# Products, half-precision parts and block turns for one row, or for both rows of a pair, in a fused Fourier and deformable convolution

## The chip, the cores and the metric

The kernel runs on one core of a Trainium2 chip. The metric is the device time of one launch in microseconds. Besides the times of plain runs there is one profiled execution, whose trace gives every instruction of the engines: TensorE (PE, its weight loads PEld), VectorE (DVE), ScalarE (ACT), GpSimd (POOL) and SyncE (SP), which issues the DMAs.

## The reference

Input: 8 images of 32 channels, 128 x 128, float32. Two layers, each with group normalisation per channel before it and a residual sum behind it. The first mixes 16 Fourier modes along each axis and adds a 1x1 mix. The second, which takes nearly all the time, is a modulated deformable 3x3 convolution: a plain 3x3 convolution yields for each pixel and each of nine taps an offset (dy, dx) and a mask, the image is sampled bilinearly at the nine shifted places, and the samples are weighed.

```python
om = lax.conv_general_dilated(x, w_om, ...) + b_om          # 27 maps: 9 x (dy, dx), 9 masks
mask = jax.nn.sigmoid(om[:, 2 * K2:])
ys = dy + ky + base_y ; xs = dx + kx + base_x
vals = jax.vmap(_bilinear_sample)(x, ys, xs) * mask[:, None]
out = jnp.einsum('bckhw,ock->bohw', vals, weight.reshape(Oc, -1, K2)) + bias
```

## The kernel before

**Work.** The images go in two groups of four (4 x 32 channels are the 128 partitions). After a prologue of some 250 us (statistics, Fourier terms, the normalised image written out with a margin) each group is walked in 64 pairs of rows, so there are 128 pairs. A bilinear weight at a shift s is a hat function, max(0, 1 - |offset - s|). For five shifts in y and five in x the weight of a tap is the product of two hats: 25 weights per tap and pixel.

**Rounds.** A pair has six rounds (ROUNDS = 3 tap rows ky x 2 image rows i; round r has ky = r // 2, i = r % 2). For a round, five links follow each other:

- *product* (GpSimd, L515): prod = hat in y times hat in x, 12 x 25 = 300 elements a partition;
- *high part*: prod as fp16, on ScalarE (L620) or VectorE (L777), which one by the table HIGH_ACT;
- *low part* (GpSimd, L524): prod minus the high part, as fp16, beside it in the tile halves;
- *turn* (VectorE, L763): halves transposed in blocks of 32 x 32, 384 columns of float32;
- *expansion* (TensorE, L994): 32 small fp16 products with selection matrices, which spread the weights into pE, four PSUM banks with one buffer. ScalarE copies one half of pE out (L626), VectorE the other (L782), each 768 elements.

prod, halves and the turned tile have two slots each.

**Steps.** The loop is a pipeline over pairs, written by hand: step N walks the rounds r = 0 to 5. Every engine has its own program of the same loop and executes it strictly in order; semaphores count finished instructions. In round r of a step, GpSimd makes the product of the round three ahead and the low part of the round two ahead, ScalarE or VectorE the high part of the round two ahead, VectorE turns the round one ahead, and TensorE expands round r. The expansion of a round waits for both copies of the round before.

In the same step TensorE also applies the weights of the pair before (L1015, into pV), transposes image strips (L1054), computes the offsets (L1027) and turns them (L1061), and runs the final convolution of a still earlier pair in round 4 (L1040). ScalarE copies out pV and the strips, and makes the sigmoid of the masks (L611, round 2), the absolute values (L630) and the hats (L634). VectorE subtracts the shifts from the offsets (L790, round 2, behind the sigmoid), copies one group of pV in round 3 (L801), and in round 4 adds bias and residual (L809, into outs, behind the convolution). GpSimd rearranges the strips (L531, round 0) and multiplies the hats by the masks (L539, round 1); the next sigmoid waits for the latter. SyncE loads rows and strips, stores the output and moves the samples (v) in 12 DMAs a step.

Of the kernel before, what the change touches and what calls it, by code (L numbers as in the profile page):

```python
# [7 lines left out]
fp16 = mybir.dt.float16  # L8
# [7 lines left out]
C = 32  # L16
# [5 lines left out]
KS = 3  # L22
# [19 lines left out]
RPX = RB * BLK  # L42
RW = QUADS * RPX
# [8 lines left out]
HIGH_ACT = (1, 0, 1, 0, 1, 0)  # L52
# [19 lines left out]
def high_count(act, n, rn):  # L72

    return n * sum(1 for a in HIGH_ACT if a == act) + sum(1 for a in HIGH_ACT[:rn + 1] if a == act)
# [5 lines left out]
def build(nc, g_count, x, wxr, wxi, wyr, wyi, mixt, mixb, womt, bom, wct, biasc,  # L80
          dft, inv, ident_d, perm, sel, cols, gtab, out):
    ctx = ExitStack()
    with ctx:
# [6 lines left out]
        def sem(name):  # L90
# [14 lines left out]
        sizes = [AW, AW, VW, VW, NT * P, NT * P, 2 * RPX, UW, 2 * UW, 2 * OMW]  # L105
# [5 lines left out]
        PH = areas[6].bitcast(fp16).rearrange("p (s n h) -> p s n h", s=2, h=2)  # L111
        U = areas[7].rearrange("p (i m k) -> p i m k", i=TILE_R, k=NSH)
        HT = areas[8].rearrange("p (s i m k) -> p s i m k", s=2, i=TILE_R, k=NSH)
# [5 lines left out]
        wsp = sb("wsp", [C, 4, C * MODES])  # L119
# [5 lines left out]
        v2 = sb("v2", [KS * C, IPG, KS, PX])  # L125
        bias_s = sb("bias_s", [P, 1])
# [22 lines left out]
        msk = sb("msk", [P, TILE_R, TAPS * IPG])  # L149
        reach = sb("reach", [P, TILE_R, 2 * TAPS * IPG])  # L150
        prod = sb("prod", [P, 2, RB, SQ])
        halves = sb("halves", [P, 2, RPX])
        half = halves[:, :, :].rearrange("p s n -> p (s n)").bitcast(fp16) \
            .rearrange("p (s m k h) -> p s m k h", s=2, m=RB, h=2)
# [177 lines left out]

        block = ctx.enter_context(nc.Block())
# [140 lines left out]
        def _(pool):  # L474
# [26 lines left out]
            def step(N, q, on, place):  # L501
                for r in range(ROUNDS):
                    ahead = rounds(on, N, q, r, 3)
                    if ahead:
                        n, qn, rn = ahead
                        i, ky = rn % TILE_R, rn // TILE_R
                        if rn == 0:
# [3 lines left out]
                        o = ky * RB  # L511
                        hy = HT[:, qn, i, o:o + RB, :].rearrange("p m (s o) -> p m s o", o=1)
                        hx = HT[:, qn, i, TAPS * IPG + o:TAPS * IPG + o + RB, :] \
                            .rearrange("p m (o s) -> p m o s", o=1)
                        nc.gpsimd.tensor_tensor(  # L515
                            prod[:, rn % 2, :, :].rearrange("p m (a b) -> p m a b", a=NSH),
                            hy.to_broadcast([P, RB, NSH, NSH]), hx.to_broadcast([P, RB, NSH, NSH]),
                            ALU.mult).then_inc(prod_done, 1)
                    ahead = rounds(on, N, q, r, 2)
                    if ahead:  # L520
                        n, qn, rn = ahead
                        pool.wait_ge((high_dve, high_act)[HIGH_ACT[rn]], high_count(HIGH_ACT[rn], n, rn))
                        pool.nop(nofuse=True)
                        nc.gpsimd.tensor_tensor(half[:, rn % 2, :, 0:SQ, 1], prod[:, rn % 2, :, :],  # L524
                                                half[:, rn % 2, :, 0:SQ, 0], ALU.subtract).then_inc(low_done, 1)
# [7 lines left out]
                    if on[0] and r == HATS_AT:  # L533
# [3 lines left out]
                        hy = HT[:, q, :, 0:TAPS * IPG, :]  # L537
                        m = msk[:, :, :].rearrange("p i (m o) -> p i m o", o=1)
                        nc.gpsimd.tensor_tensor(hy, hy, m.to_broadcast([P, TILE_R, TAPS * IPG, NSH]),  # L539
# [24 lines left out]
        def _(act):  # L564
# [34 lines left out]
            def step(N, q, on, place):  # L599
                for r in range(ROUNDS):  # L600
# [7 lines left out]
                    if on[-1] and r == SIG_AT:  # L608
# [3 lines left out]
                            msk[:, :, :],  # L612
                            pM[:, 0:PX].rearrange("p (i m) -> p i m", i=TILE_R)[:, :, 2 * TAPS * IPG:3 * TAPS * IPG],
                            ACT.Sigmoid).then_inc(msk_done, 1)
                    ahead = rounds(on, N, q, r, 2)
                    if ahead and HIGH_ACT[ahead[2]]:
                        n, qn, rn = ahead
                        act.wait_ge(prod_done, n * ROUNDS + rn + 1)
                        wait(act, pt_done, n * ROUNDS + rn - 1)
                        nc.scalar.activation(half[:, rn % 2, :, 0:SQ, 0], prod[:, rn % 2, :, :],  # L620
# [10 lines left out]
                    if on[-1] and r == RELU_AT:  # L631
                        act.wait_ge(abs_done, N + 2)
                        wait(act, prod_done, N * ROUNDS)
                        nc.scalar.activation(HT[:, 1 - q, :, :, :].rearrange("p i m k -> p (i m k)"), u, ACT.Relu,  # L634
# [26 lines left out]
        def _(dve):  # L661
# [97 lines left out]
            def turn(n, rn):  # L759

                dve.wait_ge(low_done, n * ROUNDS + (rn + 1))
                wait(dve, e_done, n * ROUNDS + (rn - 1))
                nc.vector.transpose(PT[:, rn % 2, :], halves[:, rn % 2, :]) \  # L763
                    .then_inc(pt_done, 1)

            def step(N, q, on, place):
                for r in range(ROUNDS):
                    ahead = rounds(on, N, q, r, 1)
                    if ahead:
                        n, qn, rn = ahead  # L770
                        turn(n, rn)
                    ahead = rounds(on, N, q, r, 2)
                    if ahead and not HIGH_ACT[ahead[2]]:
                        n, qn, rn = ahead
                        dve.wait_ge(prod_done, n * ROUNDS + rn + 1)
                        wait(dve, pt_done, n * ROUNDS + rn - 1)
                        nc.vector.tensor_copy(half[:, rn % 2, :, 0:SQ, 0], prod[:, rn % 2, :, :]).then_inc(high_dve, 1)  # L777
# [125 lines left out]
        def _(pe):  # L903
# [74 lines left out]
            def expand(n, rn):  # L978
# [190 lines left out]
```

## Time and profile before

| | us |
|---|---|
| median of 3 runs | 2147.44 (2115.53 to 2154.5) |
| the profiled execution | 2096.88 |
| its span, first to last instruction | 2095.1 |
| TensorE busy | 1848.6 (88%) |
| VectorE busy | 1657.5 (79%) |
| ScalarE busy | 1678.7 (80%) |
| GpSimd busy | 1445.6 (69%) |

In a timeline row the first number is the start from the span's beginning, the second the duration, both in us; in brackets stands for how long the engine had been idle before it, and which instruction's end released it. Instructions on one engine overlap by up to 0.1 us at their ends (0.2 us at the cast), so what an instruction holds its engine for is read from start to start. A busy TensorE is not TensorE at its peak: the ends of its products are modelled.

### The profile page before, as it was taken

Reading aid. Unit: us, or ns where it says so; the run is one execution under the profiler, and the core shown is the slowest. Engines: PE = TensorE matmul, PEld = TensorE weight load, DVE = VectorE, ACT = ScalarE, POOL = GpSimd, SP = SyncE. Lnnn points to the kernel's source line nnn. Section 1 sums busy time; section 2 is a strip of 40 time slices with the busy share of each in tenths; the row PEclk is TensorE's granted clock in tenths of the full one; section 3 lists DMA queues with packets and bytes.
Section 4 is the critical chain, followed back from the end, with each engine's and each line's share of the span. In section 5 each row is a group of like instructions: output and inputs, shape, how many; then the busy total and the mean of one; then the engine's idle time right before and its main releaser. Section 6 shows DMA issues by size and latency. Waiting matters only on the chain.

```text
span 2095.1 us, 126671 instructions
## 1 busy us (share of the span) xinstructions
PE 1848.6 (88%) x50113; PEld 1292.3 (62%) x50113; DVE 1657.5 (79%) x2702; ACT 1678.7 (80%) x3175; POOL 1445.6 (69%) x1869
## 2 busy tenths in 40 slices
PE   8674599999999998999998899999999999999994
PEld 3421366666666665666666666666666666666663
DVE  8486488888888886888887788888888888888882
ACT  5414588888888887888888788888888888888882
POOL 0164477777777776777777677777777777777771
PEclk9698699999999999999999999999999999999997
DMA  9058456666666665666666666666666666666663
GB/s 357 1 227 362 161 151 173 170 172 173 174 168 173 173 171 149 164 173 172 170 172 159 165 173 167 173 173 170 172 173 172 169 173 173 169 172 173 172 157 87
DMA packets 196550, 363.94 MB, mean 174 GB/s; under 512 B 39760, under 2 KB 122480, under 8 KB 192368
## 3 DMA queue, kind: packets, MB, share of 16 engines
q1 hardware_dynamic: 196464, 362.74, 62.4%
q8 instruction: 61, 1.00, 0.2%
q14 instruction: 25, 0.20, 0.0%
HBM read 159.38 MB, written 52.22 MB: 101 GB/s over the span
## 4 chain that ended last, share of the span: by engine, by line
PE 46%; DVE 16%; issue 12%; SPq 4%; POOL 4%; ACT 2%; DVEq 2%; DMA 1%; ACTq 0%; POOLq 0%
PE pV L1015 14%; PE pE L994 10%; DVE big L782 9%; PE pM L1040 9%; PE pM L1027 7%; SPq L431 4%; PE pR L1054 4%; DVE halves L777 3%; DVE big L763 2%; POOL halves L524 2%; POOL prod L515 2%; PE pM L1061 1%; DMA v<-big 1%; ACT halves L620 1%; DVE big L790 1%
## 5 line engine op out<-in xcount | busy, mean ns | idle before, releaser
L782 DVE COPY big<-pE 128x768 f32<-128x768 f32 x768 | 725.3, 944 | 197.0 <-PE pE L994 189.7
L524 POOL TENSOR_TENSOR halves<-prod,halves 128x300 f16<-128x300 f32 x768 | 604.8, 787 | 373.1 <-DVE halves L777 257.4
L626 ACT ACTIVATE big<-pE 128x768 f32<-128x768 f32 x768 | 635.0, 827 | 93.0 <-PE pE L994 92.4
L1015 PE MATMUL pV<-big 128*32 128x144 f32 x16384 | 665.6, 291 | 10.7 <-issue 6.6
L515 POOL TENSOR_TENSOR prod<-big 128x300 f32<-128x300 f32 x768 | 559.4, 728 | 75.6 <-POOL halves L524 6.5
L994 PEld LDWEIGHTS pE<-big,sel_s 32*128 32x128 f16 x24576 | 322.1, 92 | 324.4 <-issue 278.2
L994 PE MATMUL pE<-big,sel_s 32*128 32x64 f16 (+1 forms) x24576 | 408.8, 202 | 125.3 <-DVE big L782 106.1
L1015 PEld LDWEIGHTS pV<-big 128*32 128x32 f32 x16384 | 437.1, 109 | 59.5 <-issue 16.4
L763 DVE STREAM_TRANSPOSE big<-halves 128x384 f32<-128x384 f32 x768 | 438.9, 572 | 27.7 <-POOL halves L524 6.4
L640 ACT ACTIVATE big<-pV 128x432 f32<-128x432 f32 (+1 forms) x640 | 305.0, 476 | 43.5 <-PE pV L1015 17.6
L1054 PE MATMUL pR<-ident,strips 128*128 128x128 f32 x2048 | 336.5, 287 | 1.4 <-issue 1.4
L646 ACT ACTIVATE big<-pR 128x512 f32<-128x512 f32 x512 | 305.3, 596 | 23.5 <-PE pR L1054 3.9
L1054 PEld LDWEIGHTS pR<-ident,strips 128*128 128x128 f32 x2048 | 214.6, 140 | 116.2 <-issue 115.7
L1027 PE MATMUL pM<-big,wom 96*32 96x256 f32 x3072 | 195.2, 386 | 34.6 <-DMA big<-xh_scratch 33.3
L620 ACT ACTIVATE halves<-prod 128x300 f16<-128x300 f32 x384 | 224.6, 585 | 1.2 <-POOL prod L515 1.1
L1040 PE MATMUL pM<-v,wc 96*32 96x256 f32 x3072 | 200.1, 392 | 22.6 <-DMA v<-big 22.5
L777 DVE CAST halves<-prod 128x300 f16<-128x300 f32 x384 | 173.3, 451 | 0.0
L809 DVE SCALAR_TENSOR_TENSOR outs<-pM,bias_s,x1r 128x256 f32<-128x256 f32 x128 | 62.0, 484 | 117.5 <-PE pM L1040 117.5
L1027 PEld LDWEIGHTS pM<-big,wom 96*32 96x32 f32 x3072 | 101.2, 111 | 81.9 <-issue 37.6
L604 ACT ACTIVATE om_s<-pM,bom_s 128x256 f32<-128x256 f32 x128 | 60.7, 475 | 105.1 <-PE pM L1027 105.1
L1040 PEld LDWEIGHTS pM<-v,wc 96*32 96x32 f32 x3072 | 96.2, 110 | 79.1 <-DMA v<-big 26.9
L790 DVE TENSOR_TENSOR big<-pM,cols_s 128x720 f32<-128x720 f32 x128 | 114.9, 897 | 37.7 <-ACT msk L611 37.7
(81 smaller groups left out, 1328.6 us busy)
## 6 DMA issues: line engine op xcount, KB each, us to landing
v<-big SPq DMA_DIRECT2D x1536, 96.0 KB
win<-xh_scratch SPq DMA_DIRECT2D x128, 544.0 KB, 3.9
big<-xh_scratch SPq DMA_DIRECT2D x384, 136.0 KB, 2.6
big<-in_x SPq DMA_DIRECT2D x16, 1024.0 KB, 16.2
x_scratch<-big SPq DMA_DIRECT2D x16, 1024.0 KB, 3.9
x1r<-x_scratch SPq DMA_DIRECT2D x128, 128.0 KB, 2.1
out<-outs SPq DMA_DIRECT2D x128, 128.0 KB, 1.7
xh_scratch<-win SPq DMA_DIRECT2D x22, 544.0 KB, 2.9
```

The costliest lines, as they stand in the source:

```text
L515: nc.gpsimd.tensor_tensor(prod[:, rn % 2, :, :].rearrange("p m (a b) -> p m a b", a=NSH), hy.to_broadcast([P, RB, NSH, NSH]), hx.to_broadc ...
L524: nc.gpsimd.tensor_tensor(half[:, rn % 2, :, 0:SQ, 1], prod[:, rn % 2, :, :], half[:, rn % 2, :, 0:SQ, 0], ALU.subtract).then_inc(low_done, 1)
L626: nc.scalar.activation(*expanded(1 - q, r, 0), ACT.Copy).then_inc(e_act, 1)
L640: nc.scalar.activation(*evacuate(q, r), ACT.Copy).then_inc(v_act, 1)
L646: nc.scalar.activation(XT[1 - q][:, k * 512:(k + 1) * 512], pR[:, :], ACT.Copy).then_inc(xt_done, 1)
L763: nc.vector.transpose(PT[:, rn % 2, :], halves[:, rn % 2, :]) \
L782: nc.vector.tensor_copy(*expanded(1 - q, r, 1)).then_inc(e_dve, 1)
L994: last = mm(o, sel_s[part, (i + ky) * (KS + 1) + ox, :], rhs, start=(h == 0), stop=(h == 1))
L1015: last = mm(pV[r % 2][b * C:(b + 1) * C, o:o + TAPC], XT[q][:, t * P + b * C:t * P + (b + 1) * C], av[:, b * NT + t, :], start=True, stop= ...
L1027: last = mm(pM[b * C:(b + 1) * C, 0:PX], wom[:, kx, :], wino[0:KS * C, 1 - q, b, :, x0:x0 + W], start=(kx == 0), stop=(kx == KS - 1))
L1040: last = mm(pM[b * C:(b + 1) * C, PX:2 * PX] .rearrange("p (i t j) -> p t i j", i=TILE_R, t=NT), wc[:, kx, :], v2[:, b, :, :].rearrange("p ...
L1054: last = nc.tensor.transpose(pR[:, u * P:(u + 1) * P], strips[:, t:t + 2, :, :].rearrange("p s r x -> p (s r x)"), ident[:, :])
```

## The change

The five links work on both rows of a pair at once: product, high part, low part and turn are made for one ky and both values of i, three times a pair. A new function, groups, gives the group that is three, two or one rounds ahead, on every second round only. Product: rounds 1, 3, 5. High and low part: rounds 0, 2, 4. Turn: rounds 1, 3, 5. The expansion stays at six a pair. The table HIGH_ACT now has three entries: ky 0 and 2 on ScalarE, ky 1 on VectorE. The tiles prod, halves and the turned tile double; to make room, wsp (weights of the prologue) shares memory with v2. The hats and masks are stored in the order ky, i.

```diff
-HIGH_ACT = (1, 0, 1, 0, 1, 0)
+HIGH_ACT = (1, 0, 1)
...
+        def groups(on, N, q, r, ahead):
+            if (r + ahead) % TILE_R:
+                return None
+            found = rounds(on, N, q, r, ahead)
+            return found and (found[0], found[1], found[2] // TILE_R, (found[1] + found[2] // TILE_R) % 2)
...
# GpSimd
-                    ahead = rounds(on, N, q, r, 3)
+                    ahead = groups(on, N, q, r, 3)
...
-                        wait(pool, low_done, n * ROUNDS + rn - 1)
+                        wait(pool, low_done, n * KS + ky - 1)
...
-                            hy.to_broadcast([P, RB, NSH, NSH]), hx.to_broadcast([P, RB, NSH, NSH]),
+                            hy.to_broadcast([P, SRB, NSH, NSH]), hx.to_broadcast([P, SRB, NSH, NSH]),
...
-                    ahead = rounds(on, N, q, r, 2)
+                    ahead = groups(on, N, q, r, 2)
...
# ScalarE
-                    ahead = rounds(on, N, q, r, 2)
+                    ahead = groups(on, N, q, r, 2)
                     if ahead and HIGH_ACT[ahead[2]]:
...
-                        nc.scalar.activation(half[:, rn % 2, :, 0:SQ, 0], prod[:, rn % 2, :, :],
+                        nc.scalar.activation(half[:, slot, :, 0:SQ, 0], prod[:, slot, :, :],
                                              ACT.Copy).then_inc(high_act, 1)
...
# VectorE
-            def turn(n, rn):
-                dve.wait_ge(low_done, n * ROUNDS + (rn + 1))
-                wait(dve, e_done, n * ROUNDS + (rn - 1))
-                nc.vector.transpose(PT[:, rn % 2, :], halves[:, rn % 2, :]) \
+            def turn(n, ky, slot):
+                dve.wait_ge(low_done, n * KS + (ky + 1))
+                wait(dve, e_done, n * ROUNDS + (TILE_R * ky - TILE_R))
+                nc.vector.transpose(PT[:, slot, :], halves[:, slot, :]) \
                     .then_inc(pt_done, 1)
...
-                    ahead = rounds(on, N, q, r, 1)
+                    ahead = groups(on, N, q, r, 1)
...
# TensorE
-            def expand(n, rn):
-                pe.wait_ge(pt_done, n * ROUNDS + (rn + 1))
+            def expand(n, qn, rn):
+                pe.wait_ge(pt_done, n * KS + (rn // TILE_R + 1))
...
-                        src = PH[part, rn % 2, :, h].rearrange("p (b m) -> p b m", b=IPG)
+                        src = PH[part, (qn + ky) % 2, i, :, h].rearrange("p (b m) -> p b m", b=IPG)
```

VectorE's order from the subtract of round 2 to the first copy of round 5's pE, in a step of the kernel before. The turns are the STREAM_TRANSPOSE rows, the high parts the CAST rows, the copies out of pE the rows with big<-pE.

```order
L790 TENSOR_TENSOR big<-pM,cols_s 128x720
L763 STREAM_TRANSPOSE big<-halves 128x384
L777 CAST halves<-prod 128x12x25
L782 COPY big<-pE 128x2x64x6
L801 COPY big<-pV 128x3x3x48
L763 STREAM_TRANSPOSE big<-halves 128x384
L782 COPY big<-pE 128x2x64x6
L795 TENSOR_TENSOR reach<-big,reach 128x144
L809 SCALAR_TENSOR_TENSOR outs<-pM,bias_s,x1r 128x256
L763 STREAM_TRANSPOSE big<-halves 128x384
L777 CAST halves<-prod 128x12x25
L782 COPY big<-pE 128x2x64x6
```

The same stretch of VectorE in the changed kernel (its line numbers are about ten higher).

```order
L800 TENSOR_TENSOR big<-pM,cols_s 128x720
L773 STREAM_TRANSPOSE big<-halves 128x768
L792 COPY big<-pE 128x2x64x6
L811 COPY big<-pV 128x3x3x48
L792 COPY big<-pE 128x2x64x6
L805 TENSOR_TENSOR reach<-big,reach 128x144
L819 SCALAR_TENSOR_TENSOR outs<-pM,bias_s,x1r 128x256
L773 STREAM_TRANSPOSE big<-halves 128x768
L792 COPY big<-pE 128x2x64x6
```

In rounds 3 and 5 a turn of 768 columns stands between the release and the copy where a turn of 384 and a cast stood; round 4 has no turn, and the one cast of a step lies in round 0, outside this stretch.

GpSimd's order from the strips of round 0 on, in the kernel before: products are prod<-big, low parts halves<-prod,halves, the product of hats and masks big<-big,msk.

```order
L531 COPY strips<-win 128x8x17x8
L515 TENSOR_TENSOR prod<-big 128x300
L524 TENSOR_TENSOR halves<-prod,halves 128x12x25
L539 TENSOR_TENSOR big<-big,msk 128x2x180
L515 TENSOR_TENSOR prod<-big 128x300
L524 TENSOR_TENSOR halves<-prod,halves 128x12x25
L515 TENSOR_TENSOR prod<-big 128x300
L524 TENSOR_TENSOR halves<-prod,halves 128x12x25
```

The same place in the changed kernel.

```order
L537 COPY strips<-win 128x8x17x8
L521 TENSOR_TENSOR prod<-big 128x600
L545 TENSOR_TENSOR big<-big,msk 128x360
L530 TENSOR_TENSOR halves<-prod,halves 128x24x25
L521 TENSOR_TENSOR prod<-big 128x600
L530 TENSOR_TENSOR halves<-prod,halves 128x24x25
```

Before, a low part belongs to the round before the product that stands ahead of it; now a low part belongs to the product directly ahead of it (with the product of hats and masks between them once a step).

## Rows read from the trace of the kernel before

**Rows 1.** Busy us (count) of PE, PEld, DVE, ACT, POOL; then PEclk, DMA share, GB/s.
```profile
300.00:2000.00 1700.00, 1573.85 (x46313) 1145.95 (x46317) 1404.10 (x2268) 1479.86 (x2628) 1281.75 (x1672) 1.00 0.64 170
```

**Rows 2.** Waits from 300 to 2000: us in total, times, longest.
```profile
PE pE L994 <- DVE big L782: 97.0, 171, 0.8
```

**Rows 3.** Timeline of one step, TensorE: start, duration; expansions of rounds 0, 3, 4, 0.
```profile
1009.75 0.53 PE L994 MATMUL pE<-big,sel_s 32*128 32x64 f16 x32 [0.73 <-DVE big L782]
...
1016.68 0.53 PE L994 MATMUL pE<-big,sel_s 32*128 32x64 f16 x32
...
1018.89 0.53 PE L994 MATMUL pE<-big,sel_s 32*128 32x64 f16 x32 [0.22 <-DVE big L782]
...
1023.82 0.53 PE L994 MATMUL pE<-big,sel_s 32*128 32x64 f16 x32 [0.75 <-DVE big L782]
```

**Rows 4.** Timeline of the same step, VectorE, around rounds 3 and 5.
```profile
1016.29 0.90 DVE L790 TENSOR_TENSOR big<-pM,cols_s 128x720 f32<-128x720 f32 x1
...
1017.11 0.57 DVE L763 STREAM_TRANSPOSE big<-halves 128x384 f32<-128x384 f32 x1
...
1017.60 0.32 DVE L777 CAST halves<-prod 128x300 f16<-128x300 f32 x1
1017.81 0.94 DVE L782 COPY big<-pE 128x768 f32<-128x768 f32 x1
...
1021.64 0.48 DVE L809 SCALAR_TENSOR_TENSOR outs<-pM,bias_s,x1r 128x256 f32<-128x256 f32 x1 [0.73 <-PE pM L1040]
...
1022.04 0.57 DVE L763 STREAM_TRANSPOSE big<-halves 128x384 f32<-128x384 f32 x1
...
1022.53 0.33 DVE L777 CAST halves<-prod 128x300 f16<-128x300 f32 x1
...
1022.73 0.94 DVE L782 COPY big<-pE 128x768 f32<-128x768 f32 x1
```

**Rows 5.** Timeline of the same step, ScalarE and GpSimd, around round 2.
```profile
1014.91 0.23 ACT L611 ACTIVATE msk<-pM 128x72 f32<-128x72 f32 x1
1015.02 0.60 ACT L620 ACTIVATE halves<-prod 128x300 f16<-128x300 f32 x1
...
1015.44 0.84 ACT L626 ACTIVATE big<-pE 128x768 f32<-128x768 f32 x1
1015.76 0.79 POOL L524 TENSOR_TENSOR halves<-prod,halves 128x300 f16<-128x300 f32 x1 [0.47 <-ACT halves L620]
```

**Rows 6.** Groups by line over the span: busy us, mean ns | idle before.
```profile
L763 DVE STREAM_TRANSPOSE big<-halves 128x384 f32<-128x384 f32 x768 | 438.9, 572 | 27.7 <-POOL halves L524 6.4
L782 DVE COPY big<-pE 128x768 f32<-128x768 f32 x768 | 725.3, 944 | 197.0 <-PE pE L994 189.7
L801 DVE COPY big<-pV 128x432 f32<-128x432 f32 x128 | 75.9, 593 | 4.4 <-PE pV L1015 4.4
L620 ACT ACTIVATE halves<-prod 128x300 f16<-128x300 f32 x384 | 224.6, 585 | 1.2 <-POOL prod L515 1.1
L626 ACT ACTIVATE big<-pE 128x768 f32<-128x768 f32 x768 | 635.0, 827 | 93.0 <-PE pE L994 92.4
L646 ACT ACTIVATE big<-pR 128x512 f32<-128x512 f32 x512 | 305.3, 596 | 23.5 <-PE pR L1054 3.9
L515 POOL TENSOR_TENSOR prod<-big 128x300 f32<-128x300 f32 x768 | 559.4, 728 | 75.6 <-POOL halves L524 6.5
L524 POOL TENSOR_TENSOR halves<-prod,halves 128x300 f16<-128x300 f32 x768 | 604.8, 787 | 373.1 <-DVE halves L777 257.4 <-ACT halves L620 115.6
L539 POOL TENSOR_TENSOR big<-big,msk 128x360 f32<-128x360 f32 x128 | 105.0, 820 | 41.2 <-ACT big L634 41.2
L484 POOL TENSOR_TENSOR x1r<-xx 128x512 f32<-128x512 f32 x32 | 33.2, 1039 | 12.1 <-DVE big L743 12.1
L531 POOL COPY strips<-win 128x1088 f32<-128x1088 f32 x128 | 139.5, 1090 | 0.0
```

More of the change, by code:

```diff
@@ L69, in v_count, with high_count @@
     return sum(1 for a in V_ACT[:gi] if a == act)
-def high_count(act, n, rn):
-    return n * sum(1 for a in HIGH_ACT if a == act) + sum(1 for a in HIGH_ACT[:rn + 1] if a == act)
+def high_count(act, n, ky):
+    return n * sum(1 for a in HIGH_ACT if a == act) + sum(1 for a in HIGH_ACT[:ky + 1] if a == act)
 VN = [v_count(0, len(VGROUPS)), v_count(1, len(VGROUPS))]
@@ L104, in build @@
         OMW = IPG * TILE_R * PADC
-        sizes = [AW, AW, VW, VW, NT * P, NT * P, 2 * RPX, UW, 2 * UW, 2 * OMW]
+        sizes = [AW, AW, VW, VW, NT * P, NT * P, 2 * SPX, UW, 2 * UW, 2 * OMW]
         big = sb("big", [P, max(2 * HW, sum(sizes))])
@@ L520, in step @@
                     if ahead:
-                        n, qn, rn = ahead
-                        pool.wait_ge((high_dve, high_act)[HIGH_ACT[rn]], high_count(HIGH_ACT[rn], n, rn))
+                        n, qn, ky, slot = ahead
+                        pool.wait_ge((high_dve, high_act)[HIGH_ACT[ky]], high_count(HIGH_ACT[ky], n, ky))
                         pool.nop(nofuse=True)
-                        nc.gpsimd.tensor_tensor(half[:, rn % 2, :, 0:SQ, 1], prod[:, rn % 2, :, :],
-                                                half[:, rn % 2, :, 0:SQ, 0], ALU.subtract).then_inc(low_done, 1)
+                        nc.gpsimd.tensor_tensor(half[:, slot, :, 0:SQ, 1], prod[:, slot, :, :],
+                                                half[:, slot, :, 0:SQ, 0], ALU.subtract).then_inc(low_done, 1)
@@ L767, in step @@
                 for r in range(ROUNDS):
-                    ahead = rounds(on, N, q, r, 1)
+                    ahead = groups(on, N, q, r, 1)
                     if ahead:
-                        n, qn, rn = ahead
-                        turn(n, rn)
-                    ahead = rounds(on, N, q, r, 2)
+                        n, qn, ky, slot = ahead
+                        turn(n, ky, slot)
+                    ahead = groups(on, N, q, r, 2)
                     if ahead and not HIGH_ACT[ahead[2]]:
[L774 to L777, printed above, removed]
+                        n, qn, ky, slot = ahead
+                        dve.wait_ge(prod_done, n * KS + ky + 1)
+                        wait(dve, pt_done, n * KS + ky - 1)
+                        nc.vector.tensor_copy(half[:, slot, :, 0:SQ, 0], prod[:, slot, :, :]).then_inc(high_dve, 1)
                     if on[1]:
```

55 lines of the change are left out of this document (29 added, 26 removed).

## The prediction

> **What bounds the kernel now.** I read the engines' busy time in the long middle stretch first, then the sum of the waits, then one step row by row. In the 1700 us from 300 on TensorE is busy 1573.85 us, 92.6%, at a granted clock of 1.00 (its upper level, 2.4 GHz); VectorE, ScalarE and GpSimd follow with 83%, 87% and 75% [rows 1]. So TensorE is nearly the bound, and none of the other three is one by its total. The step examined lasts 14.07 us: its first expansion starts at 1009.75, that of the next step at 1023.82 [rows 3]. TensorE's 7.4% of idle time is 1.04 us of such a step, and its own work some 13.0 us.
>
> The idle time has an address. The expansion (L994) waits for VectorE's copy out of pE (L782) 171 times, 97.0 us in all [rows 2], that is 0.8 us a step over 120 steps (1700 / 14.07). In the step shown these are two stalls: 0.22 us ahead of round 4 (1018.89) and 0.75 us ahead of round 0 (1023.82) [rows 3]. pE has one buffer, so an expansion starts only when both halves of the one before have been copied out. The copies are late because VectorE works in order. At round 3: the subtract of the offsets, turn, cast, then the copy at 1017.81. At round 5: the sum into outs (released by the convolution), turn at 1022.04, cast at 1022.53, copy at 1022.73 [rows 4]. What stands between such a release and the copy is what TensorE waits for. A microsecond saved on VectorE elsewhere is worth nothing.
>
> **The change, part by part.** The counts halve and the sizes double. Prices are estimates from rows of before, with the ends that nothing here excludes: no extra time for the second row (below), and twice the time (above).
>
> *Turn (L763).* 572 ns for 384 columns [rows 6]; it holds VectorE for 0.49 us, from its start to the cast's, at both places [rows 4]. VectorE's copies of 768 and 432 elements differ by 351 ns [rows 6], 1.045 ns an element; 384 more are 0.40 us. New hold: 0.89 us (ends 0.49 and 1.06).
>
> *Casts.* VectorE makes one cast a step instead of three, now in round 0, behind the copy of round 5 and ahead of that of round 0. The casts of rounds 3 and 5, which stood between turn and copy, are gone; each held VectorE 0.20 to 0.21 us [rows 4]. The remaining cast is covered by the expansion of round 0, which must end before the next copy can start; without that cover it would cost some 0.4 us.
>
> *High part on ScalarE (L620).* 585 ns for 300 elements. ScalarE's copies of 768 and 512 elements give 0.90 ns an element (231 ns over 256) and a fixed 134 ns [rows 6]. By these 300 elements would take 404 ns, so 181 ns come from its own pattern. If those don't grow, 600 elements take 0.86 us; if they double, 1.04. I take 0.95 (ends 0.585 and 1.17).
>
> *Low part on GpSimd (L524).* 787 ns for 300. GpSimd's two-input operations of 360 and 512 elements take 820 and 1039 ns [rows 6], 1.44 ns an element; 300 more are 0.43 us, so 1.22 (ends 0.787 and 1.574). The product (L515, 728 ns) becomes 1.16 the same way. Its place changes too: before, the next product ran between a product and its low part, while the high part was made; now product, high and low of one group follow each other and GpSimd waits out the high part. Its loop is then 3 x (1.16 + 1.22 + two hand-overs of 0.14) + two high parts of 0.95 + a cast of at most 0.66 (twice its record at round 5) + 1.09 for strips, or 11.6 us, with the product by masks hidden behind a high part. That is below 14.07, so the products cost nothing while a high part is not late through them.
>
> Now the path.
>
> *Round 5 to round 0.* Release by outs as before. Turn and cast held VectorE 0.69 us, from 1022.04 to 1022.73 [rows 4]; the double turn holds it 0.89. The copy, and the expansion behind it, are **0.20 us later**. What would be late next, the low part, has had a whole round.
>
> *Round 3 to round 4.* The high part starts behind the sigmoid at 1015.02, and the low part followed its end by 0.14 us at 1015.76 [rows 5]. The sigmoid hangs on TensorE's own program, so this start does not move against TensorE. It also waits for the product by masks of the pair before: that would end at 1022.73 + 0.20 + 0.86 + 0.41 (cast) + 0.14 + 1.22 + 1.09 (strips) + 1.16 + 0.82 = 1028.63, and the next sigmoid is due at 1014.91 + 14.07 + 0.20 = 1029.18 [rows 4 to 6], so 0.5 us are left. In a group the turn stands one round ahead of its first expansion, as before, but that round must now take a double high and a double low part: 1015.02 + 0.95 + 0.14 + 1.22 = 1017.33, and 0.05 for the hand-over make 1017.38, where the turn started at 1017.11 behind the subtract [rows 4]. With 0.89 for the turn the copy starts at 1018.27, not 1017.81: **0.46 us later**. Behind it on VectorE wait the copy of pV in the same round and then round 4's; TensorE waits for the first.
>
> *Round 2 to round 3.* ScalarE's copy of round 2 (L626, 0.84 us) started at 1015.44 behind the high part [rows 5]. With the high part 0.37 longer it ends at 1016.65, and 0.14 more let the expansion of round 3 go at 1016.79 instead of 1016.68 [rows 3]: **0.11 us later**.
>
> Round 1's turn comes under the long TensorE work of round 0 and gates nothing. DMAs, TensorE's products and all evacuations keep number and size; the loads of v get more room, not less.
>
> A late expansion delays convolution, outs and the next sigmoid with it, so the three add: 0.77 us a step, times 128 pairs, is 98.6 us. The pipeline fills once through a longer chain, (0.43 + 0.37 + 0.43 + 0.40), 1.6 us. Against the profiled execution: 2096.88 + 100 = 2197. That execution is 2.4% below the median of the three runs shown, 2147.44 (2115.53 to 2154.5); on the median the sum is **2247 us**, which I give.
>
> The Trainium skill speaks against me. Its page "VectorE: DVE Perf Modes", section "The TRN2 errata", says that VectorE and ScalarE operations that read SBUF pay a fixed cost per instruction, so that large tiles should replace many small ones. By that alone the change saves three fixed costs of the turn and three of the high part in each step. The rows agree that there is such a cost (0.49 us of hold for 384 columns, of which 0.40 go by the element), but the saving of it lies where VectorE waits anyway, and what remains on the path is the element time of a second row.
>
> **The rivals.**
>
> *Faster: the second row is nearly free.* The rule of the Trainium skill's page "VectorE: DVE Perf Modes", taken to its end, is this case. If turn, high and low took as long doubled as single (their lower ends), the turn of round 3 would start at 1017.11, bounded by the subtract, and both copies would come 0.20 us earlier by the casts that went: -0.40 a step, -51 us, 2096 us. The point at which it decides is the turn's hold: under 0.69 us, the present turn plus cast, the round-5 stall shrinks. Against it speaks that VectorE's two copies show a full element time. No gain can pass TensorE's 1.04 us a step.
>
> *No change: only the turn grows as forecast, or its price is half.* With high at 0.86 and low at 1.02 or less the turn of round 3 is bounded by the subtract again: 1015.02 + 0.86 + 0.14 + 1.02 + 0.05 = 1017.09. What remains is 0.20 + 0.20 + 0.02, 54 us, 2201, the edge of slower. With a turn hold of 0.79 as well it is 0.22 a step, 28 us, 2175.
>
> *Much slower: the time doubles with the size.* High 1.17, low 1.574, hold 1.06: the turn starts at 1017.95 and the copy at 1019.01, 1.20 later; round 5 gives 0.37, round 2 0.33. That is 1.90 a step, 243 us, 2391. For it speaks only that high's 181 ns are unexplained; against it all slopes above.
>
> **How the numbers follow.** The chain forecast holds 0.65, with 0.40 to 1.15 us a step, 2199 to 2295, as its own range. No change holds 0.2, the gain 0.07, the much slower end 0.08. The range 2155 to 2315 leaves out the gain, the lower part of no change and the far end. Two per cent, 43 us, is about what a measurement of this kernel can tell from no change (its three runs spread by 1.8%): faster 0.07, within 0.20, slower 0.73.
>
> **What would show it.** Right: the turn at 0.97 us, high near 0.95, low near 1.22; in round 3 the turn waiting for the low part with VectorE idle before it; TensorE's wait for VectorE's copy up from 0.8 to about 1.5 us a step, at rounds 4 and 0; VectorE's busy total lower all the same. Wrong: a turn under 0.8, a low part under 1.0, or TensorE's waits unchanged while the step shortens; or a stall at another round, which would mean that I have missed what follows GpSimd's lost overlap.

## The result, and the profile after

| | before | after |
|---|---|---|
| median of 10 runs, us | 2136.94 (2089.64 to 2186.55) | 2339.04 (2328.7 to 2349.61) |
| span of the profiled execution, us | 2095.1 | 2337.0 |
| mean granted clock of TensorE | 0.970 | 0.946 |

The ratio is 1.112 (95% interval 1.105 to 1.120). The ratios of this document leave out runs more than 1.5% above the fastest of their kernel, the medians take all runs; by the medians it is 1.095. The kernel became slower, as forecast, but by 202 us where 100 were forecast, and the time lies above the range. The profile says in its first rows that something besides the steps has changed. From the page of the kernel after: busy time, TensorE's clock in 40 slices, and the queue that brings instructions (packets, MB, share).

```profile
PE 1911.3 (82%) x50113; PEld 1322.3 (57%) x50113; DVE 1630.2 (70%) x2062; ACT 1694.2 (72%) x3047; POOL 1309.1 (56%) x1101
...
PEclk9796899999999899998999999999999999999997
...
q8 instruction: 170, 2.79, 0.6%
```

The same row of before has 61 packets. The two halves of the span differ too, though the loops of both image groups have the same code. Busy us (count) of PE, PEld, DVE, ACT and POOL, then clock, DMA share and GB/s, in a stretch of the first loop and one of the second:

```profile
300.00:1100.00 800.00, 646.81 (x17663) 459.12 (x17664) 524.85 (x637) 569.93 (x955) 439.54 (x365) 0.93 0.54 141
1300.00:2000.00 700.00, 615.63 (x17980) 446.53 (x17980) 537.18 (x651) 579.22 (x975) 448.36 (x371) 1.00 0.61 161
```

TensorE executes 22.1 products a microsecond in the first stretch (17663 / 800) and 25.7 in the second (17980 / 700); before, it was 27.2 over both [rows 1]. So the second loop carries one loss, and the first loop a further one. The queue of instructions, from the view of the DMA in the same two stretches, agrees: 98 packets and 23.

```profile
q8 instruction: 98, 1.61, 1.0%
...
q8 instruction: 23, 0.38, 0.2%
```

The 23 come before 1415 us, with the steps written out between the two loops and the start of the second. From then on the second loop shows none up to 2000 us.

**A step of the second loop.** TensorE's expansions from round 0 to the next round 0: start, duration, in brackets the idle time ahead and its releaser.

```profile
1702.76 0.53 PE L1004 MATMUL pE<-big,sel_s 32*128 32x64 f16 x32 [0.94 <-DVE big L792]
...
1707.82 0.53 PE L1004 MATMUL pE<-big,sel_s 32*128 32x64 f16 x32
...
1709.76 0.53 PE L1004 MATMUL pE<-big,sel_s 32*128 32x64 f16 x32
...
1712.58 0.53 PE L1004 MATMUL pE<-big,sel_s 32*128 32x64 f16 x32 [0.83 <-DVE big L792]
...
1717.72 0.53 PE L1004 MATMUL pE<-big,sel_s 32*128 32x64 f16 x32 [0.94 <-DVE big L792]
```

The step lasts 14.96 us against 14.07, and 0.80 of the 0.89 us stand at the two places named ahead: round 4 now waits 0.83 us instead of 0.22, round 0 0.94 instead of 0.75 [rows 3]. The same step on the other engines:

```profile
1706.80 0.81 POOL L545 TENSOR_TENSOR big<-big,msk 128x360 f32<-128x360 f32 x1
...
1707.97 0.23 ACT L617 ACTIVATE msk<-pM 128x72 f32<-128x72 f32 x1
1708.08 0.98 ACT L627 ACTIVATE halves<-prod 128x600 f16<-128x600 f32 x1
...
1709.20 1.38 POOL L530 TENSOR_TENSOR halves<-prod,halves 128x600 f16<-128x600 f32 x1 [1.59 <-ACT halves L627]
1709.28 0.90 DVE L800 TENSOR_TENSOR big<-pM,cols_s 128x720 f32<-128x720 f32 x1
...
1710.61 0.98 DVE L773 STREAM_TRANSPOSE big<-halves 128x768 f32<-128x768 f32 x1 [0.44 <-POOL halves L530]
...
1711.52 0.92 DVE L792 COPY big<-pE 128x768 f32<-128x768 f32 x1
...
1714.04 1.05 DVE L805 TENSOR_TENSOR reach<-big,reach 128x144 f32<-128x144 f32 x1
...
1715.36 0.48 DVE L819 SCALAR_TENSOR_TENSOR outs<-pM,bias_s,x1r 128x256 f32<-128x256 f32 x1 [0.27 <-PE pM L1050]
...
1715.76 0.97 DVE L773 STREAM_TRANSPOSE big<-halves 128x768 f32<-128x768 f32 x1
...
1716.66 0.92 DVE L792 COPY big<-pE 128x768 f32<-128x768 f32 x1
```

This is the forecast chain of round 3, link by link: sigmoid, high part (0.98), low part (1.38), VectorE idle for 0.44 us, turn, copy. The turn holds VectorE from 1710.61 to 1711.52, 0.91 us. At round 5 the sum into outs releases turn and copy, which come 0.40 and 1.30 us behind it.

**A stall of the first loop.** TensorE again, earlier in the span, from an expansion of round 5 (1008.77) to the next of round 0 (1015.20) and what follows it:

```profile
1008.77 0.53 PE L1004 MATMUL pE<-big,sel_s 32*128 32x64 f16 x32
...
1015.20 0.83 PE L1004 MATMUL pE<-big,sel_s 32*128 32x64 f16 x32 [4.69 <-issue]
...
1018.42 1.67 PE L1025 MATMUL pV<-big 128*32 128x144 f32 x24 [2.39 <-issue]
...
1019.85 2.52 PE L1037 MATMUL pM<-big,wom 96*32 96x256 f32 x24
```

Ahead of 1015.20 TensorE has done nothing for 4.69 us, and for another 2.39 a little later, and "issue" says that it waits for nothing that the profile shows. ScalarE and VectorE run dry behind it (5.01 and 4.45 us of idle time ahead of their next copies of pE); GpSimd works on until 1016.23. Then TensorE's products run long: the 24 of pV take 1.67 us where they take 0.94 elsewhere in this window, those of the offsets 2.52 where a step without a stall has 1.49. That is the clock's lower level (1.2 of 2.4 GHz) after the idle time: the granted clock is 0.50 from 1015.20 to 1018.40, 0.54 from there to 1022.30, then 1.00 again. The first loop's mean of 0.93 has such stretches in it. Measured from one expansion of round 5 to the next, 13 steps of this execution last over 19 us (mean 23.98), all in the first loop, every fourth step but for one distance of six. The loop's body is a turn of two steps, so it is every second turn. In the second loop no step does so; from 1450 to 2000 us their mean is 15.03.

### The profile page after: what moved, and what is told of

Same layout as the page of the kernel before. It is cut to its first block, busy times and chain, and to the rows that moved or that the text cites. A ratio compares the mean times of both kernels' runs of the same rounds, so it can differ in the third digit from the quotient of the medians.

```text
span 2337.0 us, 124063 instructions
## 1 busy us (share of the span) xinstructions
PE 1911.3 (82%) x50113; PEld 1322.3 (57%) x50113; DVE 1630.2 (70%) x2062; ACT 1694.2 (72%) x3047; POOL 1309.1 (56%) x1101
## 4 chain that ended last, share of the span: by engine, by line
PE 57%; issue 15%; DVE 14%; ACT 6%; SPq 3%; DMA 2%; DVEq 2%; POOL 1%; ACTq 0%; POOLq 0%
PE pV L1025 21%; PE pE L1004 13%; DVE big L792 10%; PE pM L1037 8%; PE pM L1050 8%; PE pR L1064 5%; SPq L440 2%; ACT prod L579 2%; DVE big L753 2%; ACT big L633 2%; PE pM L1071 1%; ACT halves L627 1%; DMA xh_scratch<-win 1%; DMA v<-big 1%; POOL halves L530 1%
## 5 line engine op out<-in xcount | busy, mean ns | idle before, releaser
L530 POOL TENSOR_TENSOR halves<-prod,halves 128x600 f16<-128x600 f32 x384 | 534.6, 1392 | 826.2 <-ACT halves L627 574.1
L1025 PE MATMUL pV<-big 128*32 128x144 f32 x16384 | 690.7, 296 | 57.2 <-issue 51.1
L1004 PE MATMUL pE<-big,sel_s 32*128 32x64 f16 (+1 forms) x24576 | 420.2, 204 | 264.4 <-DVE big L792 196.7
L1025 PEld LDWEIGHTS pV<-big 128*32 128x32 f32 x16384 | 448.7, 111 | 118.9 <-issue 72.5
L521 POOL TENSOR_TENSOR prod<-big 128x600 f32<-128x600 f32 x384 | 490.0, 1276 | 0.1
L773 DVE STREAM_TRANSPOSE big<-halves 128x768 f32<-128x768 f32 x384 | 374.2, 974 | 90.3 <-POOL halves L530 88.7
L627 ACT ACTIVATE halves<-prod 128x600 f16<-128x600 f32 x256 | 254.1, 993 | 0.0
L1037 PE MATMUL pM<-big,wom 96*32 96x256 f32 x3072 | 212.9, 413 | 34.6 <-DMA big<-xh_scratch 33.2
L537 POOL COPY strips<-win 128x1088 f32<-128x1088 f32 x128 | 139.5, 1090 | 0.0
L805 DVE TENSOR_TENSOR reach<-big,reach 128x144 f32<-128x144 f32 x128 | 133.1, 1040 | 1.7 <-ACT big L637 1.7
```

What stands on the lines that cost most here:

```text
L521: nc.gpsimd.tensor_tensor(prod[:, slot, :, :].rearrange("p m (a b) -> p m a b", a=NSH), hy.to_broadcast([P, SRB, NSH, NSH]), hx.to_broadca ...
L530: nc.gpsimd.tensor_tensor(half[:, slot, :, 0:SQ, 1], prod[:, slot, :, :], half[:, slot, :, 0:SQ, 0], ALU.subtract).then_inc(low_done, 1)
L773: nc.vector.transpose(PT[:, slot, :], halves[:, slot, :]) \
L1004: last = mm(o, sel_s[part, (i + ky) * (KS + 1) + ox, :], rhs, start=(h == 0), stop=(h == 1))
L1025: last = mm(pV[r % 2][b * C:(b + 1) * C, o:o + TAPC], XT[q][:, t * P + b * C:t * P + (b + 1) * C], av[:, b * NT + t, :], start=True, stop= ...
L1037: last = mm(pM[b * C:(b + 1) * C, 0:PX], wom[:, kx, :], wino[0:KS * C, 1 - q, b, :, x0:x0 + W], start=(kx == 0), stop=(kx == KS - 1))
```

## The experiments

**Which part is the steps, which the stall.** The theory after this reading: TensorE's instructions for the first loop are loaded again in every second turn, because its program has become longer. The change adds no product to it, but seven register instructions to the two-step body (32 to 39, counted in the two programs; a turn goes from 1616 to 1623 instructions in the traces): waits on pt_done now count n*KS, while the others on TensorE count n*ROUNDS, so the targets are worked out apart. If the place in the instruction memory is what matters, moving the loop must remove the stall and leave the rest. The edit of e1_shift160, on the kernel after, puts 40 products of one element (160 instructions, no part of the kernel's work) at the start of TensorE's program, once, behind its first wait:

```diff
             pe.wait_ge(ident_ld, 16)
+            for _ in range(40):   # 12 in e3_shift48; on before: 4 in e2_before_shift16, 40 in e5_before_shift160
+                mm(pR[0:1, 0:1], ident[:, 0:1], ident[:, 0:1], start=True, stop=True)
```

> The changed kernel with 40 tiny products (160 TensorE instructions) put at the start of TensorE's program, which do no work of the kernel and only move its loops to later places in the code. Theory A: TensorE's loop of the first group is loaded again from memory at every second turn, since the seven register instructions that the change adds to its body push it over a border of the code's blocks; moved by 160 it fits, the code transfers in the first half and the 22 to 25 us steps go, all 128 steps take about 15.0 us as in the second half, and the profiled span falls from 2337 to about 2215 (0.97 us x 128 over before's 2095 is 2219). Rival B: the slow first half has nothing to do with the code's place (transfers, the first group's data, the order of work); the span stays at 2337 within 10 us. The Trainium skill, page Runtime: NRT & Kernel Launch, section Instruction fetch mechanics, states that instruction memory is refilled in blocks and that a taken branch to a block that is not held stalls; this is what A rests on.

Measured: 2204.23 us (2202.48 to 2209.99), 1.042 times before (1.031 to 1.052); span 2208.2. 160 more instructions took 135 us off the median of after. The first stretch has lost its difference, and the page counts 53 packets of instructions in the whole run. The 170 of after are 117 more, nine for each of its 13 stalls. The stretch:

```profile
300.00:1100.00 800.00, 703.58 (x20664) 511.93 (x20665) 617.54 (x747) 663.58 (x1117) 514.86 (x426) 1.00 0.60 161
```

A step lasts 15.03 us in this stretch and 15.06 from 1300 to 2000, and none over 19.

**The same on the kernel before.** If it is the code's place and not the changed schedule, the kernel before must be able to fall into the same stall. e2_before_shift16 adds 16 instructions to it.

> The kernel before with 4 tiny products (16 TensorE instructions) at the start of TensorE's program, nothing else. Theory A: its loop of the first group fits with fewer than seven instructions to spare (the changed kernel has seven more and does not fit), so moved by 16 it does not fit either: code transfers and steps of 22 us and more come in the first half, and the span grows from 2095 by about 110 to 135 us, 2205 to 2230. Rival B: no effect, 2095 within 10 us.

Measured: 2223.32 us (2220.99 to 2244.18), 1.050 times before (1.040 to 1.061). 14 steps, all in the first loop, last over 19 us (mean 22.95); the steps of the second last 14.09, against 14.08 before. Its first stretch:

```profile
300.00:1100.00 800.00, 673.80 (x18636) 475.20 (x18632) 560.39 (x914) 594.20 (x1057) 515.43 (x673) 0.93 0.56 147
```

Sixteen instructions that do nothing cost the kernel before 96 us between the medians on the same chip (2223.32 - 2127.55). VectorE, ScalarE and GpSimd have the same work in both.

**Further in.** e3_shift48 moves the changed kernel by 48, less than the 160 that cured it.

> The changed kernel with 12 tiny products (48 instructions) at the start of TensorE's program. Theory A, by the instructions counted between the two loops: now neither group's loop fits; code transfers in both halves, and the span is about 2215 + 2 x 120 = 2455. Rival B: 2337 within 10 us.

Measured in one run: 2584.25 us, span 2582.3. 41 steps last over 19 us (mean 23.42): in the first loop every second step with one left out, so nearly every turn, and in the second every fourth. The page counts 422 packets of instructions, 369 above the 53, again nine for each stall. Both stretches have lost speed and clock:

```profile
300.00:1100.00 800.00, 599.15 (x16070) 420.47 (x16062) 477.10 (x581) 517.20 (x869) 400.93 (x333) 0.90 0.50 130
1300.00:2000.00 700.00, 571.38 (x15775) 404.19 (x15776) 470.99 (x571) 509.71 (x853) 393.55 (x326) 0.94 0.54 142
```

The second loop stalls as expected; the first does so twice as often as I had allowed for. The price of one stall comes out alike three times: (2337.0 - 2208.2) / 13 = 9.9 us, (2231.8 - 2086.0) / 14 = 10.4 against the moved kernel of the next run, and (2582.3 - 2208.2) / 41 = 9.1.

**A base without stalls.** e5_before_shift160 moves the kernel before by 160.

> The kernel before, with 40 tiny products (160 instructions) at the start of TensorE's program, as e1_shift160 has them. Theory A: the runs of before spread from 2099 to 2150 us because its first loop fits with next to nothing to spare and is loaded again now and then (its profiled run shows one such step, 22.3 us); moved by 160 it never is. Then the span is about 2085 (one stall of 8 to 9 us less than 2095), the runs lie within 10 us of each other, and e1_shift160 over this kernel gives the price of the schedule alone, about 1.058. Rival: the spread of before comes from elsewhere (its runs spread as much here), and the median stays near 2127.

Measured: 2087.38 us, 0.9875 of before (0.983 to 0.992). Its six runs lie between 2083.18 and 2088.04, while 17 runs of before next to them lie between 2084.55 and 2156.79. The profiled execution of before has one step of 22.30 us, that of the moved kernel none, and its first stretch runs at the full clock:

```profile
300.00:1100.00 800.00, 746.71 (x22056) 544.63 (x22048) 668.25 (x1081) 703.75 (x1252) 609.87 (x796) 1.00 0.65 172
```

So the kernel before already stood at the border, and its median here carries some 34 us that the move takes away (2121.13 - 2087.38). What the change itself costs is read between the moved kernels: 2204.23 / 2087.38 = 1.056, or 2208.2 - 2086.0 = 122.2 us between the profiled spans, 0.95 us a step. The two come from different chips, on which the kernel before has medians of 2127.55 (e1 to e4) and 2121.13 (e5 to e8). The rest of the runs take the moved kernel of e1 apart.

**The high part of round 2 on VectorE.** If round 4's wait comes from the longer chain high, low, turn, an earlier high part must shorten it. e4_dve_high gives the last group's high part to VectorE.

```diff
-HIGH_ACT = (1, 0, 1)
+HIGH_ACT = (1, 0, 0)
```

> As e1_shift160, and the high part of ky = 2 is made on VectorE instead of ScalarE (HIGH_ACT 1, 0, 0): VectorE idles 1.4 us ahead of the copy of round 2 and its cast takes 0.53 us, where ScalarE's took 0.98 behind the sigmoid. Theory (the low part of ky = 2 is late for the turn of round 3): the low part starts over 1 us earlier, the turn of round 3 is bounded by the subtract, the wait ahead of round 4 falls from 0.83 to about 0.4 us, the 0.2 us ahead of round 3 goes, and the step falls from 15.0 to about 14.4 us: 75 us less than e1_shift160, about 2140. Rival: the turn's own length is what counts in round 3 and the low part is early enough: the wait ahead of round 4 falls by less than 0.1 us, and the span stays within 25 us of e1_shift160.

Measured: 2142.24 us (2139.72 to 2144.31), span 2137.8, 70 us below e1; the step is 14.49.

```profile
1601.91 1.07 DVE L787 CAST halves<-prod 128x600 f16<-128x600 f32 x1
...
1603.12 1.40 POOL L530 TENSOR_TENSOR halves<-prod,halves 128x600 f16<-128x600 f32 x1 [0.55 <-DVE halves L787]
...
1604.26 0.90 DVE L800 TENSOR_TENSOR big<-pM,cols_s 128x720 f32<-128x720 f32 x1
...
1605.08 0.97 DVE L773 STREAM_TRANSPOSE big<-halves 128x768 f32<-128x768 f32 x1
...
1605.97 0.92 DVE L792 COPY big<-pE 128x768 f32<-128x768 f32 x1
...
1607.03 0.53 PE L1006 MATMUL pE<-big,sel_s 32*128 32x64 f16 x32 [0.33 <-DVE big L792]
...
1612.23 0.53 PE L1006 MATMUL pE<-big,sel_s 32*128 32x64 f16 x32 [0.99 <-DVE big L792]
```

The turn now starts behind the subtract with no idle time, and round 4 waits 0.33 us, not 0.83. The cast did not become the 0.53 us expected: beside GpSimd's product by masks (1601.75 to 1602.56) it takes 1.07, about what ScalarE took. What helps is that it ends 1.28 us ahead of the subtract's start, where the high part of after ends 0.22 ahead. Round 0 keeps its wait (0.99, 0.94 in after): nothing was taken from the turn there.

**The turn split again.** e6_split_turn leaves products, high and low parts in pairs and makes the turn six times, one row each, as before.

```diff
-            def turn(n, ky, slot):
-                dve.wait_ge(low_done, n * KS + (ky + 1))
-                wait(dve, e_done, n * ROUNDS + (TILE_R * ky - TILE_R))
-                nc.vector.transpose(PT[:, slot, :], halves[:, slot, :]) \
+            def turn(n, qn, rn):
+                i, ky = rn % TILE_R, rn // TILE_R
+                slot, cut = (qn + ky) % 2, slice(i * RPX, (i + 1) * RPX)
+                dve.wait_ge(low_done, n * KS + (ky + 1))
+                wait(dve, e_done, n * ROUNDS + (rn - 3))
+                nc.vector.transpose(PT[:, slot, cut], halves[:, slot, cut]) \
                     .then_inc(pt_done, 1)
...
-                    ahead = groups(on, N, q, r, 1)
+                    ahead = rounds(on, N, q, r, 1)
```

> As e1_shift160, but the turn is undone: it is made again for one row at a time, 384 columns, a round ahead of its expansion, six a pair; product, high and low part stay doubled. Theory: the turn's element time for the second row, 0.40 us, leaves the path at round 5 and at round 3; the step falls from 15.0 to about 14.25 us, the span from 2208 to about 2106. Rival: at round 3 the low part's lateness is the whole of it, and the shorter turn helps at round 5 alone: 0.4 us a step, 2157. Rival: the turns count nothing: 2208 within 15 us.

Measured: 2131.58 us (2129.32 to 2134.89), 1.014 times before (1.011 to 1.018); span 2127.0, 81 us below e1. More instructions, less time. It is 21 us more than I expected, and the rows show why:

```profile
1604.32 0.53 PE L1006 MATMUL pE<-big,sel_s 32*128 32x64 f16 x32 [0.56 <-DVE big L792]
...
1609.75 0.23 ACT L617 ACTIVATE msk<-pM 128x72 f32<-128x72 f32 x1 [0.17 <-POOL big L545]
...
1611.63 0.54 PE L1006 MATMUL pE<-big,sel_s 32*128 32x64 f16 x32 [0.32 <-issue]
...
1614.00 0.53 PE L1006 MATMUL pE<-big,sel_s 32*128 32x64 f16 x32 [0.38 <-DVE big L792]
```

Round 0 waits 0.56 us (0.94 after), round 4 0.38 (0.83), but the sigmoid now waits 0.17 us for GpSimd's product by masks. High part and copy of round 2 follow it on ScalarE; that copy ends at 1611.53, and round 3, which needs it, idles for 0.32. In a shorter step GpSimd's serial order is no longer covered.

**Both.** e7_split_dve is e6_split_turn with HIGH_ACT = (1, 0, 0).

> As e6_split_turn, and the high part of ky = 2 on VectorE as in e4_dve_high. Theory: the two causes add, since one is the turn's length at rounds 3 and 5 and the other the time at which round 3's turn may start: 14.5 us (e4_dve_high) less up to 0.8 is 13.7 us a step, a span near 2040, below the kernel before. Rival: with the low part early the turn of round 3 is bounded by the subtract, and another wait, the products or TensorE's 13.0 us, takes over at 14.0 us: 2080.

Measured: 2060.84 us (2058.64 to 2064.0), 0.975 of before (0.969 to 0.982); span 2060.2, step 13.86, halfway between the theory's 13.7 us (2040) and the rival's 14.0 (2080). So a kernel with product, high and low part in pairs can be faster than the moved kernel before, 2087.38. As its high parts also lie on other engines than those of before, this is not the price of pairing alone.

**The pairs kept, everything earlier.** Last, all four links in pairs, but placed one round earlier, so that turns lie ahead of the releases. e8_early, on e1_shift160:

```diff
-HIGH_ACT = (1, 0, 1)
+HIGH_ACT = (0, 1, 0)
...
# GpSimd, product
-                    ahead = groups(on, N, q, r, 3)
+                    ahead = groups(on, N, q, r, 4)
...
# GpSimd low part, ScalarE and VectorE high part: three places
-                    ahead = groups(on, N, q, r, 2)
+                    ahead = groups(on, N, q, r, 3)
...
# VectorE, turn
-                    ahead = groups(on, N, q, r, 1)
+                    ahead = groups(on, N, q, r, 2)
```

> As e1_shift160 (double turns), but product, high part, low part and turn are all made one round earlier, so that the turns stand in rounds 0, 2 and 4 and none stands between outs or the subtract's release and the copies of rounds 5 and 3; high parts of ky 0 and 2 on VectorE, ky 1 on ScalarE. Theory: what costs is the place of the turn in VectorE's order, not its total; with the turns away from rounds 3 and 5 both waits of TensorE shrink, the step is about 13.7 us and the span about 2040. Rival: the long turn and cast only move the lateness to the copies of rounds 2 and 4, and the span is no better than e4_dve_high, 2138.

Measured: 2020.84 us (2020.01 to 2022.13), 0.957 of before (0.951 to 0.963), and 0.968 of the moved kernel before on the same chip (2020.84 / 2087.38). Span 2018.1, step 13.51. It is the fastest of all.

```profile
1602.23 0.40 DVE L805 TENSOR_TENSOR reach<-big,reach 128x144 f32<-128x144 f32 x1
...
1602.63 0.48 DVE L819 SCALAR_TENSOR_TENSOR outs<-pM,bias_s,x1r 128x256 f32<-128x256 f32 x1
...
1603.04 0.96 DVE L792 COPY big<-pE 128x768 f32<-128x768 f32 x1
...
1604.14 0.53 PE L1006 MATMUL pE<-big,sel_s 32*128 32x64 f16 x32
...
1613.34 0.53 PE L1006 MATMUL pE<-big,sel_s 32*128 32x64 f16 x32
...
1613.97 0.98 DVE L773 STREAM_TRANSPOSE big<-halves 128x768 f32<-128x768 f32 x1 [0.32 <-PE pE L1006]
```

Behind the sum into outs comes the copy at once, 0.41 us after it, and no expansion waits 0.15 us or more for VectorE. The turn takes its 0.98 us behind the copies, where it now waits for TensorE. How TensorE's wait for the copy went, from the view of the waits between 1300 and 2000 (us in total, times, longest), kernel by kernel: e5 (before, moved), e1 (after, moved), e4, e6, e7; e8 has no such row.

```profile
PE pE L996 <- DVE big L782: 43.1, 75, 0.8
```

```profile
PE pE L1006 <- DVE big L792: 82.2, 93, 0.9
```

```profile
PE pE L1006 <- DVE big L792: 62.7, 97, 1.0
```

```profile
PE pE L1006 <- DVE big L792: 46.2, 97, 0.6
```

```profile
PE pE L1006 <- DVE big L792: 36.4, 51, 0.7
```

## Why the prediction was wrong, point by point

**The bound: right.** TensorE is nearly the bound, and what it waits for is VectorE's copy. e8 takes that wait away, with the same amount of work in pairs, and gains 183 us over e1 (2204.23 - 2020.84, on two chips). Besides the place of the four links e8 changes the engine of each high part, so the 183 us belong to both.

**The turn: right.** 0.974 us a record, a hold of 0.91 (0.89 forecast). From the page of after, groups by line (busy us, mean ns of one | idle time ahead, and what ended most of it):

```profile
L530 POOL TENSOR_TENSOR halves<-prod,halves 128x600 f16<-128x600 f32 x384 | 534.6, 1392 | 826.2 <-ACT halves L627 574.1
...
L521 POOL TENSOR_TENSOR prod<-big 128x600 f32<-128x600 f32 x384 | 490.0, 1276 | 0.1
L773 DVE STREAM_TRANSPOSE big<-halves 128x768 f32<-128x768 f32 x384 | 374.2, 974 | 90.3 <-POOL halves L530 88.7
...
L627 ACT ACTIVATE halves<-prod 128x600 f16<-128x600 f32 x256 | 254.1, 993 | 0.0
```

**High, low and product: close, and too small.** The high part takes 0.99 (0.95 forecast). The low part takes 1.39 where I took 1.22, the product 1.28 where I took 1.16: 300 more elements cost 605 and 548 ns, 2.0 and 1.8 ns an element, not the 1.44 read from other two-input operations [rows 6]. This is a mis-sized term: 0.17 us more on round 3's path.

**Round 5 to round 0: right.** The wait goes from 0.75 to 0.94, +0.19 (0.20 forecast). e6 undoes the turn alone and gets it back.

**Round 3 to round 4: the mechanism right, the size short.** The wait goes from 0.22 to 0.83, +0.61 (0.46 forecast); the low part's 0.17 is about that difference. e4 makes the high part earlier and takes half a microsecond off.

**Round 2 to round 3: did not come.** 0.11 us forecast; the distance between these expansions went from 1.92 to 1.94 us. ScalarE's copy did come later, 0.79 us behind the start of the high part (1708.08 to 1708.87) where it had been 0.42 [rows 5], as forecast. Before, it had ended 0.40 us ahead of the expansion [rows 3, 5], as TensorE has other work between the two (pV and strips). Now it ends at 1709.71 and the expansion starts 0.05 us behind it: the 0.14 us taken for this hand-over was too much.

**The sum of the schedule: near.** 0.77 us a step forecast; 0.89 in the step shown, 0.95 between the moved kernels' spans: 122 us for 98.6. The much slower rival's figure, 2391, lies closer to the time than mine, but its mechanism, times that double with the size, is not what happened: high part, turn and product rose by factors of 1.70, 1.70 and 1.75, the low part by 1.77. The rival that the second row is nearly free, for which I had named the Trainium skill's page "VectorE: DVE Perf Modes" (section "The TRN2 errata"), falls too: a turn of 768 columns takes 974 ns and one of 384 takes 572, so 402 ns of the 572 go by the element. In e8, where these larger operations lie away from the release, they don't hold up TensorE.

**GpSimd's cover: thinner than forecast.** I left 0.5 us between the product by masks and the sigmoid; it is 0.36 (1707.61 to 1707.97), and in e6, with a shorter step, it is gone.

**The step that failed** is the sentence "DMAs, TensorE's products and all evacuations keep number and size", by which TensorE's own time stayed as it was: a term put at nothing. The sentence is true, and it is not all that TensorE executes. The waits' targets are instructions as well, and in the kernel after TensorE's loop is loaded again while it runs, which costs 135 us (2339.04 - 2204.23). That its place in the code decides is shown by e1, e2, e3 and e5, which move the loop and change no work. That the seven new instructions brought it there is argued: TensorE's two programs differ in length by these seven in each loop alone, and 16 instructions ahead of the loop do the same to the kernel before, but no run takes the seven out by themselves. I had read from the diff that a wait counts n*KS instead of n*ROUNDS, priced the wait and not the code. The row that could have warned me was on the page of before, 61 packets of instructions, together with a spread of 1.8% in three runs: I used the spread only to say what can be measured, and did not ask where it comes from.

**The 202 us, added up.** The schedule costs 117 us (2204.23 - 2087.38) and the reloads of after 135; from this go the some 50 us by which the median of before lies above its moved kernel (2136.94 - 2087.38). My base, the median of before, held such a share too. With 117 for my 100 the same sum would have ended near 2264 (2147.44 + 117), inside the range; the reloads carried the time out of it.

**Left open.** Why the loop reloads in every second turn of after and in nearly every turn of e3's first loop was not settled; the border was not searched beyond 0, 16, 48 and 160 added instructions, and 48 made it worse before 160 made it better. Nor was it tried to keep the code short by counting pt_done in the same unit as the others. The kernel before, with its links for one row, was not tried one round earlier either: that the early place makes e8 faster than e1 is likely from the rows, but how much of its gain over the kernel before comes from pairs, how much from the place and how much from the engines of the high parts is not shown.

## What to carry to other kernels

Before a change to a long hand-written loop is priced, count every instruction of its body on the engine with the longest program, those for waits' targets included, and look at the packets of the instruction queue and at idle time put down to "issue"; dummy instructions ahead of the loop, in more than one number, tell a loss by code from a loss by schedule. Where an engine works in order, an operation between a release and the copy that others wait for costs its whole element time, however much it saves in total: make it before the release (e8) or keep it small (e6). Compare schedules only between kernels that are both free of reloads.

## What the runs showed of the hardware that I had not expected

**Code that is loaded again inside a loop.** A stall takes 4.69 and 2.39 us of idle time in the step shown, some 10 us with what follows it, and it comes with instruction packets of 16.4 KB (1.61 MB in 98). Sixteen instructions far from the loop bring it into the kernel before, 160 take it out of the kernel after. The Trainium skill, page "Runtime: NRT & Kernel Launch", section "Instruction fetch mechanics", states that instruction memory is refilled in blocks of 16 KiB, 256 instructions, and that a taken branch whose target is not in the current window of two pages has to wait until the target's page is fetched. The packets' size agrees, and so does the place of the stalls: each of the 13 of after, 4.0 to 4.7 us of idle time, lies ahead of an expansion of round 0, with which the loop's body begins. Taken by the letter, a body of 1616 to 1623 instructions would wait at every turn; here it did so at none (e1, e5), at every second (after, e2) or at nearly every one (first loop of e3), and the measurement decides.

**It lowers the clock as well.** After the idle time TensorE's products ran at the lower level (granted clock 0.50 at first; pV 1.67 us against 0.94), so the first loop's granted clock is 0.93 in after and 0.90 in e3, and 1.00 in e1.

**A neighbour that slows VectorE.** The update of reach (L805, two SBUF inputs of 144 elements) took 0.41 us in the step of before that was shown, 1.05 in that of after, where it runs beside GpSimd's low part of 600 elements, and 0.40 in e8, where GpSimd idles at that moment. The Trainium skill's page "GPSIMD Engine Reference", section "8. Key points", states that GpSimd shares its SBUF interfaces with VectorE and contends with instructions of two SBUF inputs; the last two numbers agree with it. It cost nothing in after, since the sum into outs behind it waits for the convolution (0.27 us in the step shown). In e4 and e6 it takes 1.47 and 1.28 us, the sum follows it with no idle time, and starts 0.31 and 0.30 us behind the convolution's end instead of 0.25 (medians from 1300 to 2000 us): there it begins to delay the release itself.
